# Who weighs the routed units of an eight-core transformer block: VectorE from PSUM in place of GpSimd, with a new order of masks, copies and dummies

## The edit

In the first half VectorE multiplies each routed unit by its mask as it reads PSUM, so it waits for the mask copy; GpSimd multiplies nothing there. VectorE also adds the first two units (`sum_early`), GpSimd the last two, once the second half's mask is ready. The units go through three PSUM banks where they had two. The first mask's transpose comes one layer-two product later in the list but after the projection, which moves ahead of it; the second half's transposes, router and mask products move later. In front of the FFN: the inverse deviation of `c` is one GpSimd power of four columns where it was two of two columns; the output copy of the first half is shared by ScalarE and VectorE; dummy products (`keep_warm`) are added, one before the fifth score tile and four before the second half's scales; the state product moves behind that score tile, and the first two operations of VectorE behind it change places.

```diff
-        unit_banks = 3, 3, 4, 3, 4, 3, 4, 3, 4, 3
+        unit_banks = 3, 3, 4, 1, 3, 4, 1, 3, 4, 1
...
-            keep_warm(3, 1, 512, True)
+            keep_warm(3, 2, 512, True)
+            b_scores(0, 4)
             b_state(0)
-            b_scores(0, 4)
...
             b_values(1)
+            keep_warm(3, 4, 512, True)
             b_scales(1)
...
-            before_l1 = {8: [lambda: b_outputs(1, 1)], 10: [lambda: b_project(1)], 14: [lambda: c_transposes(1)],
-                         16: [lambda: c_router(1)]}
+            before_l1 = {8: [lambda: b_outputs(1, 1)], 10: [lambda: c_mask_transpose(0)], 18: [lambda: c_router(1)],
+                         28: [lambda: c_mask_transpose(1)], 30: [lambda: c_weights(1, 0), lambda: c_weights(1, 1)]}
             before_l2 = {
...
-                3: [lambda: c_mask_transpose(0)],
+                3: [lambda: b_project(1)],
                 4: [lambda: c_weights(0, 0)],
                 5: [lambda: c_weights(0, 1)],
-                6: [lambda: c_weights(0, 2)],
+                6: [lambda: c_transposes(1), lambda: c_weights(0, 2)],
                 7: [lambda: c_weights(0, 3)],
-                12: [lambda: c_mask_transpose(1)],
-                13: [lambda: c_weights(1, 0), lambda: c_weights(1, 1)],
-                14: [lambda: c_weights(1, 2)],
-                15: [lambda: c_weights(1, 3)],
+                15: [lambda: c_weights(1, 2), lambda: c_weights(1, 3)],
                 17: [lambda: fold(0)],
...
 # VectorE, use_unit, first half
-                    v.tensor_scalar(yraw(pr), acc, b2, None, ALU.add).then_inc(s("y_used"), 1)
+                    v.scalar_tensor_tensor(yraw(pr), acc, b2, mb[:, h, pr, :], ALU.add, ALU.mult).then_inc(s("y_used"), 1)
...
+            def sum_early(pr):
...
+                tt(yacc[:, 0, :], yacc[:, 0, :], yraw(pr), ALU.add).then_inc(s("y_early"), 1)
...
 # VectorE's order
+            b_output_copy(0)
...
-            use_unit(0, 1)
             c_top2(0, [])
             b_residual(1)
             c_stats(1)
-            use_unit(0, 2)
+            use_unit(0, 1)
             normalize(1, "c", xn2, PAIRS[0])
             normalize(1, "c", xn2, PAIRS[1])
+            use_unit(0, 2)
             c_low(1)
+            sum_early(0)
+            sum_early(1)
             c_logits(1, [lambda: None, lambda: use_unit(0, 3)])
...
 # GpSimd's order
-            for k in range(2):
-                power("c0", k + 1, PAIRS[k])
             power("a1", 1, slice(0, C2))
+            power("c0", 1, slice(0, C2))
             for n in POOL_MASKS[1]:
                 mask(1, n)
             router_exp(0)
-            for k in range(2):
-                power("c1", k + 1, PAIRS[k])
-            weigh_unit(0)
-            weigh_unit(1)
+            power("c1", 1, slice(0, C2))
             router_exp(1)
-            sum_unit(0, 0)
-            sum_unit(0, 1)
-            weigh_unit(2)
-            sum_unit(0, 2)
-            weigh_unit(3)
-            sum_unit(0, 3)
+            pool.wait_ge(s("m_ready"), 2)
+            for pr in range(EARLY, E // 2):
+                sum_unit(0, pr)
```

More of the change, by code:

```diff
@@ L84 @@
 OUTPUT_ORDER = ((0, 2, 3, 1), (0, 2, 1, 3)), ((0, 1, 3, 2), (1, 2, 0, 3))
+EARLY = 2
 W1_CHUNK = 3
@@ L321, in build, with sums_before @@
         B_OUT = 2
-        unit_banks = 3, 3, 4, 3, 4, 3, 4, 3, 4, 3
+        unit_banks = 3, 3, 4, 1, 3, 4, 1, 3, 4, 1
+        def sums_before(h):
+            return 0 if h == 0 else E // 2 - EARLY
         def weight_bank(h, pr):
@@ L331, in fold_bank @@
         def fold_bank(h, c2):
-            return 1 if h == 0 or c2 < 2 else 0
+            return 0 if h == 0 or c2 < 2 else x_bank(1)
         def l1_bank(t):
@@ L636, in b_outputs @@
                     if h == 1:
-                        pe.wait_ge(s("o_ready"), 2)
+                        pe.wait_ge(s("o_ready"), 1)
+                        pe.wait_ge(s("o_copied"), 1)
                 for j in order[part]:
@@ L655, in b_project @@
             def b_project(h):
-                pe.wait_ge(s("o_ready"), 2 * h + 2)
+                pe.wait_ge(s("o_ready"), 2 * h + 1)
+                if h == 0:
+                    pe.wait_ge(s("o_copied"), 1)
                 for c2 in range(C2):
@@ L727, in l2 @@
                         pe.wait_ge(s("r_log"), 1)
+                    elif bank == score_bank(1, 4 * BH - 1):
+                        pe.wait_ge(*score_read(1, 4 * BH - 1))
                 if h == 0 and u == 0:
@@ L736, in fold_block @@
             def fold_block(h, c2, y, first):
-                return mm(PS[:, fold_bank(h, c2), (C2 * h + c2) * D:(C2 * h + c2 + 1) * D], y[:, c2 * P:(c2 + 1) * P],
-                          cst[:, C_II:C_II + D], start=first)
+                return by_column_halves(fold_bank(h, c2), slice((C2 * h + c2) * D, (C2 * h + c2 + 1) * D),
+                                        y[:, c2 * P:(c2 + 1) * P], cst[:, C_II:C_II + D], start=first)
             def fold(h):
[L743 to L746, removed]
+                pe.wait_ge(s("y_sum"), sums_before(h) + (E // 2 - EARLY if h == 0 else E // 2 - 1))
+                if h == 1:
                     pe.wait_ge(s("out_ready"), 1)
@@ L966, in b_output_copies @@
                 act.wait_ge(s("pv_done"), BH * (h + 1))
-                for k in range(2):
+                for k in range(1 if h == 0 else 2):
                     a(o32[:, h, :].rearrange("p (r b a i) -> p a b r i", r=POS, b=BH, a=2)[:, k],
@@ L1025, in _ @@
             between = {3: lambda: b_score_copy(1, 2), 5: lambda: b_score_copy(1, 4), 7: lambda: b_output_copies(1),
-                       9: lambda: c_mask_copy(0), 11: lambda: c_weights_copy(0, 0),
-                       13: lambda: (c_weights_copy(0, 1), c_high(1)), 15: lambda: c_weights_copy(0, 2),
-                       17: lambda: c_weights_copy(0, 3)}
+                       9: lambda: c_mask_copy(0), 10: lambda: c_weights_copy(0, 0),
+                       12: lambda: c_weights_copy(0, 1), 14: lambda: (c_high(1), c_weights_copy(0, 2)),
+                       16: lambda: c_weights_copy(0, 3)}
             for t in range(NT1):
@@ L1035, in _ @@
                 gelu(1, t)
-                if t == 7:
+                if t == 9:
                     c_mask_copy(1)
@@ L1204, in normalize @@
             def normalize(h, key, x, cols=range(C2)):
-                dve.wait_ge(s(f"rstd_{key}{h}"), 2 if cols[0] else 1)
+                dve.wait_ge(s(f"rstd_{key}{h}"), 1)
                 for c2 in cols:
@@ L1256, in b_mask, with b_output_copy @@
                    ALU.mult).then_inc(s(f"masked{h}"), 1)
+            def b_output_copy(h):
+                dve.wait_ge(s("pv_done"), BH * (h + 1))
+                v.tensor_copy(o32[:, h, :].rearrange("p (r b a i) -> p a b r i", r=POS, b=BH, a=2)[:, 1],
+                              PS[64:128, B_OUT, 0:BH * CH].rearrange("p (b r i) -> p b r i", b=BH, r=POS)
+                              ).then_inc(s("o_copied"), 1)
             def b_residual(h):
@@ L1272, in c_stats @@
                     stats_merge(f"c{h}", PAIRS[g])
-                for g in range(2):
-                    stats_eps(f"c{h}", PAIRS[g])
+                marks[f"c{h}", 0] = ch.k
+                stats_eps(f"c{h}")
             def c_low(h, k=0):
@@ L1334, in use_unit @@
                 b2, pr = b2_sb[:, unit:unit + 1], unit - 1
-                if h == 1 and unit > 0:
+                if unit > 0:
                     dve.wait_ge(s(f"m_loaded{h}{pr}"), 1)
-                    if pr >= 2:
-                        dve.wait_ge(s("y_sum"), 4 * h + pr - 1)
+                    if h == 1 and pr >= 2:
+                        dve.wait_ge(s("y_sum"), sums_before(h) + pr - 1)
                 dve.wait_ge(s("l2_done"), 9 * h + 2 * unit + 1)
@@ L1354, in use_unit @@
                                                ALU.add, ALU.mult).then_inc(s("y_last"), 1)
+            def sum_early(pr):
+                dve.wait_ge(s("y_used"), pr + 2)
+                if pr > 0:
+                    dve.wait_ge(s("y_early"), pr)
+                tt(yacc[:, 0, :], yacc[:, 0, :], yraw(pr), ALU.add).then_inc(s("y_early"), 1)
             def finish(h, cols):
@@ L1375, in _ @@
             b_decayed_queries(0)
+            b_mask(0, 0)
             b_decayed_values(0)
-            b_mask(0, 0)
             b_mask(0, 2)
@@ L1492, in mask @@
                                 .broadcast_to([P, 2, 2, CH]), ALU.mult).then_inc(s(f"pool_masked{h}"), 1)
[L1494 to L1497, removed]
             def sum_unit(h, pr):
+                first = EARLY if h == 0 else 0
+                pool.wait_ge(s("y_used"), 5 * h + pr + 2)
                 if h == 0:
[L1501 to L1505, removed]
+                    pool.wait_ge(s("y_early"), EARLY)
+                if pr > first:
+                    pool.wait_ge(s("y_sum"), sums_before(h) + pr - first)
                 g.tensor_tensor(yacc[:, h, :], yacc[:, h, :], yraw(pr) if h == 0 else ytmp[:, pr % 2, :], ALU.add
```

## The computation

```python
h = tok(x)                                   # embeddings, three rounds of messages, logits
h = h + attn(layernorm(h))                   # chunks of 128, decay mask, then w_proj
x = layernorm(h)
shared = gelu(x @ W1s + b1s) @ W2s + b2s
rw = softmax(x @ Wr);  topw, topi = top_k(rw, 2);  topw /= topw.sum(-1)
mask = sum(one_hot(topi, 8) * topw)
priv = gelu(x @ W1p[e] + b1p[e]) @ W2p[e] + b2p[e]      # every expert e
h = h + shared + sum_e(priv[e] * mask[e])
```

## Where the time went without the edit

| | before |
|---|---|
| median of 3 runs, us | 121.45 (120.89 to 122.0) |
| the profiled execution's own time, us | 122.13 |
| span of its slowest core, us | 120.6 (cores 116.3 to 120.6) |
| mean granted TensorE clock, cores 0 to 7 | 0.971 0.957 0.985 0.971 0.958 1.000 0.971 0.971 |
| busy, slowest core | TensorE 86%, VectorE 60%, ScalarE 58%, GpSimd 33% |

### Its profile

How to read it: one execution, slowest core, us unless ns; L and a number is a source line. 1 busy time by engine, 2 the same in 40 slices (tenths; PEclk the granted TensorE clock), 3 DMA queues, 4 the chain that set the end, 5 groups by cost and what they waited for, 6 DMA issues and landing times.

```text
span 120.6 us, 2983 instructions; the slowest of 8 cores (116.3 to 120.6 us)
## 1 busy us (share of the span) xinstructions
PE 103.2 (86%) x912; PEld 62.2 (52%) x912; DVE 72.1 (60%) x221; ACT 69.3 (58%) x168; POOL 40.1 (33%) x51
## 2 busy tenths in 40 slices
PE   3859997998889798879987999979969996699992
PEld 1229876766877443446644534635334441356471
DVE  1366263076551537978858599854956698255441
ACT  4396666458575575755175867273837763445700
POOL 7441510010101062466207015400840599404610
PEclk9999999999999999985599999999999999859999
DMA  2994049940000000000000000000000000000011
GB/s 37 245 259 182 0 107 266 217 167 0 0 0 5 0 0 0 0 0 8 0 8 3 0 0 0 5 0 3 5 0 0 0 5 0 3 0 0 5 43 44
DMA packets 1759, 4.88 MB, mean 40 GB/s; under 512 B 208, under 2 KB 848, under 8 KB 1616
## 3 DMA queue, kind: packets, MB, share of 16 engines
q1 hardware_dynamic: 1744, 4.69, 14.5%
HBM read 4.43 MB, written 0.26 MB: 39 GB/s over the span
## 4 chain that ended last, share of the span: by engine, by line
PE 55%; DVE 18%; issue 10%; ACT 6%; POOL 3%; DMA 3%; DVEq 1%; ACTq 0%; POOLq 0%
PE PS L369 53%; DMA words_sb<-in_words 3%; DVE xn L1207 2%; DVE pre L1153 2%; ACT hT L838 1%; POOL rstd_c L1442 1%; ACT square L838 1%; DVE probs L1253 1%; DVE mtok L1323 1%; DVE rw L1316 1%; DVE m L1321 1%; DVE rmax L1310 1%; DVE rw L1314 1%; ACT gu L838 1%; POOL rstd_u L1442 1%
## 5 line engine op out<-in xcount | busy, mean ns | idle before, releaser
L838 ACT ACTIVATE gring<-PS,sm 128x512 f32<-128x512 f32 x36 | 23.0, 684 | 11.1 <-PE PS L369 11.1
L369 PE MATMUL PS<-gring,w_sb 128*64 128x512 f32 x72 | 19.5, 618 | 0.5 <-DVE yacc L1342 0.5
L369 PE MATMUL PS<-xs,w_lo 128*64 128x512 f16 x72 | 14.9, 393 | 0.0
L369 PE MATMUL PS<-xs,w_hi 128*64 128x512 f16 x72 | 14.8, 392 | 0.0
L369 PE MATMUL PS<-idle 128*128 128x128 f16 (+2 forms) x84 | 13.2, 295 | 1.9 <-DVE idle L1077 1.9
L369 PEld LDWEIGHTS PS<-idle 128*128 128x128 f16 x84 | 6.7, 103 | 5.5 <-issue 4.3
L1442 POOL TENSOR_TENSOR rstd_u<-ve_u,minus_half 128x1 f32<-128x1 f32 x3 | 1.7, 555 | 22.1 <-ACT square L838 22.1
L369 PEld LDWEIGHTS PS<-xs,w_hi 128*64 128x64 f16 x72 | 5.0, 111 | 7.7 <-issue 6.3
L1253 DVE TENSOR_TENSOR probs<-PS,decay 128x512 f32<-128x512 f32 x12 | 7.8, 682 | 1.4 <-PE PS L369 1.4
L1491 POOL TENSOR_TENSOR probs<-probs,decay 128x512 f32<-128x512 f32 x4 | 5.1, 1273 | 8.8 <-ACT probs L838 8.8
L369 PE MATMUL PS<-probs,vx 128*32 128x128 f32 x128 | 7.4, 348 | 0.0
(11 more groups left out here) (200 smaller groups left out, 239.2 us busy)
## 6 DMA issues: line engine op xcount, KB each, us to landing
w_raw<-in_w SPq DMA_DIRECT2D x2, 576.0 KB, 9.0
w_sb<-in_w SPq DMA_DIRECT2D x1, 576.0 KB, 11.0
tw<-in_towerw SPq DMA_DIRECT2D x1, 544.0 KB, 8.1
ids_sb<-in_ids SPq DMA_DIRECT2D x1, 512.0 KB, 9.0
wa<-in_attnw SPq DMA_DIRECT2D x1, 470.0 KB, 5.6
words_sb<-in_words SPq DMA_DIRECT2D x1, 320.0 KB, 3.7
tw<-in_towerw SPq DMA_DIRECT2D x1, 256.0 KB, 5.1
sm<-in_small SPq DMA_DIRECT2D x1, 251.5 KB, 3.5
```

Source lines behind the costliest of these rows:

```text
L369: return nc.tensor.matmul(o, lhsT, rhs, start=start, stop=stop, skip_group_check=True)
L838: return nc.scalar.activation(o, i, f, **kw)
```

## Expected

The prediction took the FFN as bound by TensorE, working in program order and idle where small VectorE results come late. It summed 121.45 - 4.2 (waits) - 1.2 (clock) - 0.3 (front) = 115.8 us, range 113.6 to 118.4.

## Timing with the edit

Change in run time: -4.7%.

The kernel after took 115.92 us (median of 4 runs, 114.94 to 116.24), the kernel before 121.72 us in the same comparison (4 runs, 120.89 to 122.9). The ratio is 0.953, 95% interval 0.944 to 0.962: 5.8 us less. In some executions cores of one or both dies run at a low clock throughout; ratios leave these out, and where a kernel gave no ratio its stretches are read on cores at granted clock 1.00.

A forecast was written before the change was run, and what follows sets the result against it.

The forecast's parts named there:

- share their time: FFN router chain: VectorE's small operations share time with GpSimd's weighing and adding; one takes 0.16 us alone, 1.16 beside GpSimd.
- four to five such stretches: Second mask's chain: without GpSimd's four weighings and with two sums held back, it shortens by four to five 1.16 us stretches.
- 4.2 us expected of 4.5: FFN: 4.2 us of TensorE's 4.5 us idle time come back; some waiting of the transposes is left.
- five waits of TensorE, 4.5 us: FFN idle before both mask transposes, second half's transposes and one second-layer product: 0.90 + 0.50 + 0.95 + 1.62 + 0.51 us.
- the wait for a unit bank (0.51 us): FFN, before one second-layer product: a third accumulator bank takes away TensorE's 0.51 us wait.
- the first mask's 0.90 us: FFN: first mask no longer waits behind a unit's read (0.7 us); its transpose goes later, removing TensorE's 0.90 us idle.
- the masks' transposes: TensorE's FFN order: first mask's goes two layer-one tiles later, second mask's two more tiles and one product later.
- The step with the wrong sign: the front: Before the FFN: dummies and single power of four columns gain 0.3 us; dummies fill idle time, may cost at low clock.
- The clock: 1.2 us expected: Steady work should remove the late FFN dip (about 1.7 us lost); the slowest core keeps one dip; 1.2 us gained.
- The strongest way to slower, 122.8 us: VectorE, waiting for ScalarE's mask copies before each unit, delays the second half, and dummies cost time: 122.8 us; slower 0.03.
- 3 us for that: Slower case: VectorE's waits for mask copies delay the second half's normalization and logits by some 3 us.
- 1.5 for dummies at half clock: Slower case, in front of the FFN: the dummies run at half clock and cost 1.5 us.

## Looking back

### Why the prediction was right in its total, and where a step missed

**The main cause.** TensorE's waits in the FFN were for small VectorE operations, and these were slow because GpSimd was reading and writing SBUF at the same moment. With nothing changed in the old kernel but that GpSimd keeps its eight weighings and sums until the second mask is ready, the time fell from 121.44 to 117.58 us and the FFN, on cores that were granted full clock, from 49.60 to 46.19 us. With nothing changed in the new kernel but that GpSimd weighs and adds again, the FFN grew from 44.39 to 47.14 us, 2.70 of it one wait before the second mask. Both ways the forecast named this cause, and it is the larger part of the gain. What counts is when GpSimd works: its weighings needn't move to VectorE for these 3.4 us.

**How VectorE is held.** The prediction said that VectorE's and GpSimd's operations "share their time". They don't share it. A 128x32 operation of 0.16 us took 1.16, and in the kernel where GpSimd weighs again three such operations ended 0.04 to 0.06 us behind the end of the GpSimd operation beside them. VectorE's reads of PSUM kept their 0.75 us. The Trainium skill, page "SBUF — State Buffer", section "Who interferes with whom", calls this an exclusive lock on a port pair, taken by VectorE operations with two SBUF inputs or in a two-port mode, and not by those with one input outside it; by that rule, the traces agree for the operations with two inputs and for the reads of PSUM. A 128x4 `tensor_scalar` (1.16 us) and a cast (1.03 us) were held with one input, a 128x4 reciprocal (0.18 us) was not; in which mode they ran no run shows. The count was right: four to five such stretches were forecast, and the chain of the second mask fell from 6.7 to 2.1 us. Weighing on VectorE costs nothing beside it: the read with its bias took 0.75 us and the read with bias and mask takes 0.75.

**The waits taken back: 4.2 us expected of 4.5.** The prediction added up five waits of TensorE, 4.5 us, and counted 4.2 as gained. All five went, and one of 0.25 us for a Gelu came, so that 4.2 us is also what was measured: in the new kernel with the products of its fold (the step that adds up the expert halves) whole again, as in the old one, the waits shown are 0.54 us in place of 4.77 and the FFN 45.41 us in place of 49.60. The kernel after shows 1.01 us of waits, as its shorter fold comes to GpSimd's last sum 0.47 us too soon; that belongs to the fold. What is left is not where the prediction put it, before the transposes.

**What took them back was partly misread.** The prediction gave the wait for a unit bank (0.51 us) to the third bank; with GpSimd held back it vanished with two banks, because the read that TensorE waited for stood behind the slow chain in VectorE's list and began 6.4 us sooner (29.0 us into the FFN in place of 35.4). It gave the first mask's 0.90 us to a read moved out of the way and to the transpose's new place; with TensorE's old order put back in the new kernel the wait was gone too, so the moved read, without the new order, was enough. The new order of TensorE as a whole is worth 0.41 us (44.80 to 44.39): it saves a 0.68 us wait before the router and brings the 0.25 us for a Gelu. The prediction also moved the masks' transposes too far: it had the first two layer-one tiles later and the second two tiles and a product later, where ten and 28 tiles stand ahead of them in both kernels and each moved behind one layer-two product, the first behind the projection too.

**The step that is missing: the fold.** The change also splits the products that add the two expert halves of the sum into two of 64 columns. The sum had no term for it. Whole products put back, the FFN grew by 1.02 us (44.39 to 45.41): the halves save 1.5 us of work, of which 0.47 return as the wait for GpSimd's last sum. A group of four blocks takes 0.47 us from start to start in place of 1.03. The Trainium skill, page "TensorEngine Tiling (Array Packing)", section "Key Properties", says that different tiles can load weights and multiply in parallel; the trace agrees, as sixteen half products take less than half of the time of eight whole ones, and their sixteen weight loads of 138 ns each fit in 0.58 us. At full clock this is the second largest part.

**The step with the wrong sign: the front.** A gain of 0.3 us was counted for dummies and the single power of four columns. At full clock the front became 0.43 us longer (18.64 to 19.07). With the front put back it was 18.66; with the two powers alone put back, 18.78. Two powers of two columns let VectorE normalize the first pair while GpSimd works on the second, and TensorE transpose it; one power of 1.01 us holds back all four columns, and TensorE waits 1.65 us in one piece in place of 0.80 and 0.19. The prediction gave no working for the single power's gain; in sum it is shorter (1.01 us against 1.39 for the two), but the time to the first result was what TensorE waited for. The four new dummies took the place of a wait of 0.71 us for ScalarE and cost nothing: counted from the first attention product, the product behind them started at 14.10 us with them and at 14.30 without (core 5 of either kernel).

**The clock: 1.2 us expected.** The lengths above those of a full-clock core, averaged over the eight cores of one execution each, were 1.22 us (FFN) and 1.01 (front) before, 0.32 and 0.68 after: 1.2 us less. In the FFN the dips went with the waits: with GpSimd held back in the old kernel the excess there was 0.07 us. In front of the FFN six of eight cores still dipped after. Over one execution each, the clock stayed up there on 17 of 32 cores in four kernels with the new front (one of them with two powers) and on 5 of 24 in three with the old one, which speaks for the new front, but no run shows that it is the dummies. Where a dip falls differs from core to core, so this term is an average, not a number for one core.

**The sum.** At full clock the FFN gives 5.2 us: 4.2 of waits and 1.0 of the fold. The front takes 0.4 back, the clock gives 1.2. That makes 6.0 us, against 5.8 measured (121.72 to 115.92) and 5.7 expected (from 121.45). The forecast of 115.8 us, where 115.92 was measured, so owes some of its closeness to luck, two misses that nearly cancel: the fold left out (1.0 us) on one side, the front counted as 0.3 us gained where it lost 0.4 on the other.

**The strongest way to slower, 122.8 us,** was that VectorE would wait for ScalarE's mask copies and be late with the second half. Its two terms, 3 us for that and 1.5 for dummies at half clock, make 120.3 us on top of the forecast 115.8; no third is given. VectorE waits 0.85 and 0.62 us before its first two weighings, by the profile for TensorE's products of these units and not for the copies, but the copies ended only 0.17 and 0.16 us before the reads began (84.27 and 84.44, 86.54 and 86.70), so the margin was thin. It had normalized the second half by 86.1 us, while TensorE came for it at 87.8.

### What to carry to other kernels

When small VectorE operations of one kind have two lengths, 0.16 and 1.16 us here, lay GpSimd's timeline beside them; if their ends coincide, move GpSimd's work behind the chain first, as one added wait on GpSimd gave 3.4 us. A long operation that feeds a pipeline should be judged by when its first part is ready, not by its total, before it is merged. Read the whole diff for what it changes on the bounding engine: the split of the fold products, three lines, was worth more (1.0 us) than the engine's whole new order (0.4 us).

### What the runs showed of the hardware

While GpSimd multiplied or added 128x512 elements, 1.27 us each, VectorE's operations on two SBUF tensors that began beside it ended only with it: 1.12 to 1.16 us for 128x32 elements that take 0.16 to 0.19 alone. Fewer elements didn't help: a scalar operation on 128x4 took 1.16 us too; a cast of 128x32 took 1.03. A reciprocal of 128x4 (0.18 us) and the reads of PSUM (0.75 us) were not held. Products of 128x128 fp32 weights on 64 moving columns go at 129 ns each (1.03 us for eight), and at 29 ns each when taken as halves of 64 weight columns (0.47 us for sixteen).
